# Constant matmuls in KDA's waits and around the norms, and half of KDA's output projection moved behind growing level 32

## The chip, the cores and the metric

One Trainium2 chip, all eight of its cores. Every core runs the same program on one of eight batch items; nothing is passed between cores. The metric is device microseconds (us) of the slowest core, over whole executions. A core has five engines that run programs of their own and meet at semaphores: TensorE (PE, matmuls; its weight loads are listed as PEld), VectorE (DVE), ScalarE (ACT), GpSimd (POOL) and SyncE (SP, which issues the transfers here). TensorE is granted one of two clocks, 1.2 or 2.4 GHz; the profile gives the mean granted clock of a stretch as a share of the full one (1.00 is 2.4 GHz throughout, 0.50 is 1.2).

## The reference

Each core has one item x of 256 tokens by 256 features, in float32. Two layers, each an attention and a mixture of experts, and after each of the four parts a layernorm:

```python
x = layernorm(x + KDA(x))       # 16 heads of 128, delta rule with decay, gated output
x = layernorm(x + MoE0(x))      # 8 experts of 512, silu-GLU, the best 2 of a token
x = layernorm(x + GQA(x))       # 16 query heads, 4 key heads of 16
x = layernorm(x + FFN1(x))      # a = MHA(layernorm(x)), 16 heads of 128; h = x + a;
                                # h + MoE1(layernorm(h)), 4 experts of 256, gelu
```

KDA is a recurrence over time: for each token the state S (128x128 a head) is decayed, `kv = k S`, `S += k ((v - kv) beta)`, and the output is `q S`. q, k and v come from projections, a causal convolution over four tokens, silu and a norm. The output is normed by head, gated by a fifth projection, and projected back to 256 features with Wo.

## The kernel before

The program of each engine is written out by hand, in the order in which it runs, and the engines wait for each other at semaphores. Each part of the model is a block (`kda_phase`, `expert_phase`, `gqa_phase`, `mha_phase`); at a block's end all engines meet at a barrier.

*KDA.* The recurrence is done in chunks of 128 tokens, two heads (a *pair*, four chunks) at a time; there are eight pairs. What a chunk's tokens do to each other is a triangular matrix I + N whose inverse is needed. The inverse T is grown from blocks of 2 tokens by joining blocks: `grow_x(n, l)` multiplies a block of N by T, ScalarE copies the product to X, `grow_t(n, l)` multiplies X by U (T turned), VectorE puts that into T and turns it again. The levels l = 0 to 5 join blocks of 2, 4, 8, 16, 32 and 64 tokens; the text calls them "growing 2" to "growing 64". Each step needs the one before, and up to growing 16 they work on 32 rows.

So that TensorE has work meanwhile, pass n of its loop (n from 0 to 6) grows the inverse of pair n and does its state and output, between pieces of pair m = n+1: projections (`project(m, p, e)`, p for q, k, v, gate and decay) and the eight products of k with k and q in blocks of 1 to 64 tokens (`gram(m, 0)` to `gram(m, 7)`), ahead of which GpSimd decays k (L251). `project_out(n - 1, e)` (L504 to 510) is the output projection of the pair before, head e: two matmuls of 256 columns, gathered in one PSUM bank over all pairs. Pair 7 is done alone, behind the loop. Before the change the middle of a pass is this:

```python
            grow_x(n, 2); project(m, 4, 0); project(m, 4, 1); grow_t(n, 2)
            grow_x(n, 3)
            ...
                project_out(n - 1, 0)
            grow_t(n, 3)
            grow_x(n, 4)
            ...
                project_out(n - 1, 1)
            keep_warm(pe, K, BG[0])
            grow_t(n, 4)
            grow_x(n, 5); gram(m, 0); keep_warm(pe, K, BQ); grow_t(n, 5); ...
```

*Constant matmuls.* `keep_warm` (L52 to 59) issues matmuls of the identity with ones into a PSUM bank that holds nothing at that time; by default 384 columns each (`blocks=3`). Nobody reads the result. The kernel before has 200 of them. They wait for nothing but their turn in TensorE's order.

*Weights of KDA.* SP's queue issues, in this order: the projection weights of pair n+1 (w_proj, 1 MB, and w_f), then, when `project_out` has done both halves of pair n-1 (semaphore `s_wo`, L508), w_out of pair n+1 into the buffer that this frees, then the projection weights of pair n+2. TensorE starts on those of pair n+2 in the same pass (`project(m + 1, 2, 0)`, v's projection).

*Norms.* Behind each part, VectorE takes mean and variance, ScalarE the inverse root, VectorE scales (L982), TensorE turns the result with four transposes (L994), VectorE and ScalarE copy them to xT, and the next part starts. `keep_warm` stands ahead of the transposes.

*MHA.* Eight steps of two heads. TensorE does the scores of step n, projections of q and k of the next, v of this one, turns the softmaxed probabilities (`turn_probs`, L1546), projects the output of step n-1 (`project_out`, L1564) and multiplies the turned probabilities with v (`mix`, L1554 and L1555). VectorE writes the probabilities (L1682); GpSimd writes the rotated q and k of the step behind (L1607). In the last step alone `project_out(n - 1)` stands ahead of `turn_probs(n)`.

Of the kernel before, what the change touches and what calls it, by code (L numbers as in the profile page):

```python
# [55 lines left out]
def keep_warm(pe, K, out, times=1, blocks=3):  # L56

    for _ in range(times):
        pe.matmul(out[:, 0:blocks * P], K["ident"], K["ones"].rearrange("p m i -> p (m i)")[:, 0:blocks * P], start=True, stop=True)  # L59


def kda_phase(nc, ctx, T, W, K):
# [14 lines left out]
    xT, xres, bank = T["xT"], T["xres"], T["bank"]  # L77
    LAST = PAIRS - 1
# [227 lines left out]
    def _(pe):  # L306
# [235 lines left out]
        for n in range(LAST):  # L542
            m = n + 1
            project(m, 1, 0); turn_k(n); project(m, 1, 1)
            grow_x(n, 0); project(m, 0, 0); grow_t(n, 0); project(m, 0, 1)
            grow_x(n, 1); project(m, 3, 0); grow_t(n, 1); project(m, 3, 1)
            grow_x(n, 2); project(m, 4, 0); project(m, 4, 1); grow_t(n, 2)
            grow_x(n, 3)
            if n == 0:
                keep_warm(pe, K, BG[0])  # L550
            else:
                project_out(n - 1, 0)
            grow_t(n, 3)
            grow_x(n, 4)
            if n == 0:
                keep_warm(pe, K, BG[0])
            else:
                project_out(n - 1, 1)
            keep_warm(pe, K, BG[0])
            grow_t(n, 4)  # L560
            grow_x(n, 5); gram(m, 0); keep_warm(pe, K, BQ); grow_t(n, 5); keep_warm(pe, K, BQ, 1, 2); k_sumsq(m); v_even(n)
            gram(m, 1); turn_v(m); state(n); gram(m, 2); read_state(n)
            if m < LAST:
                project(m + 1, 2, 0)
            gram(m, 3); v_odd(n)
            if m < LAST:
                project(m + 1, 2, 1)
            q_sumsq(n); gram(m, 4)
            output(n); gram(m, 5); gram(m, 6); o_sumsq(n); gram(m, 7); keep_warm(pe, K, BX, 1, 2)
        turn_k(LAST); keep_warm(pe, K, BV, 2)  # L570
        for l in range(GROW):
            grow_x(LAST, l)
# [10 lines left out]
        keep_warm(pe, K, BV, 4)  # L583
        for e in range(HEADS):
            project_out(LAST, e)

    @block.scalar
    def _(act):
# [518 lines left out]
def expert_phase(nc, ctx, T, K, W, name, experts, F, glu, slots, route, tail, lead=None, add_input=False, out=None):  # L1107
# [52 lines left out]
    @block.tensor  # L1160
    def _(pe):
        if lead is not None:
            keep_warm(pe, K, bank[7], 2)
            lead.turn(pe)
            pe.wait_ge(lead.copied, 2)

        def enter(e, f):
            s, i = e % SLOTS, e * FT + f
            if f == 0:
                pe.wait_ge(*landed[s].at(e // SLOTS, 48))  # L1170
            if i >= IN:
                pe.wait_ge(read.sem, i - IN + 1)
            for m in range(up):
                for k in range(2):
                    ins = pe.matmul(bank[i % IN][:, m * TB:(m + 1) * TB], w_in[s][:, m, k, f * P:(f + 1) * P], xT[:, k, :], start=(k == 0), stop=(k == 1))  # L1175
            ins.then_inc(s_in.sem, 1)

        def leave(e):
            s = e % SLOTS
            pe.wait_ge(*read.at(e, FT))  # L1180
            if e >= 2:
                pe.wait_ge(*s_add.at(e - 2, NT))
            for t in range(NT):
                o = down_of(e, t)
                for f in range(FT):
                    ins = pe.matmul(o, hid[e % 2][:, f, t * P:(t + 1) * P], w_dn[s][:, f, :], start=(f == 0), stop=(glu and f == FT - 1))  # L1186
                if not glu:
                    ins = pe.matmul(o, K["onerow"], b_dn[s][0:1, :], start=False, stop=True)  # L1188
                ins.then_inc(s_dn.sem, 1)

        logits(pe)
        for e in range(experts):
            for f in range(FT):
                enter(e, f)
                if e >= 1 and f == (FT - 1 if e == experts - 1 else 1):
                    leave(e - 1)
        leave(experts - 1)
        if out is None:
            keep_warm(pe, K, bank[7], 2)
            tail.turn(pe)  # L1200

    @block.scalar
    def _(act):
# [55 lines left out]
def gqa_phase(nc, ctx, T, K, W, tail, last):  # L1259
# [51 lines left out]
    def _(pe):  # L1311
# [59 lines left out]
        for t in range(NT):  # L1371
            for k in range(2):
                ins = pe.matmul(bank[3 + t][:, 0:D], encT[:, k, t * P:(t + 1) * P], wo[:, k, :], start=(k == 0), stop=(k == 1))
            ins.then_inc(s_out.sem, 1)
        keep_warm(pe, K, bank[7], 5)
        last.turn(pe)

    @block.scalar
    def _(act):
# [77 lines left out]
def mha_phase(nc, ctx, T, K, W, tail):  # L1457
# [45 lines left out]
    def _(pe):  # L1503
# [70 lines left out]
        for n in range(STEPS):  # L1574
            scores(n)
            if n < LAST:
                project_qk(n + 1, 1)
            if n + 2 <= LAST:
                project_qk(n + 2, 0)
            if n == 0:  # L1580
                keep_warm(pe, K, BPT[0], 2)
            if n >= 1:
                project_v(n)
            if n == LAST:
                project_out(n - 1)
                keep_warm(pe, K, BQK[0], 2)
            turn_probs(n)
            if n == LAST:
                keep_warm(pe, K, BQK[0])
            if 1 <= n < LAST:  # L1590
                project_out(n - 1)
            mix(n)
        keep_warm(pe, K, BQK[0])
        project_out(LAST)
        keep_warm(pe, K, BPT[0], 2)
        tail.turn(pe)

    @block.gpsimd
    def _(pool):
# [264 lines left out]
```

## Time and profile before

| | us |
|---|---|
| runs of the kernel before (median of three) | 590.27 (589.51 to 592.0) |
| the profiled execution | 590.19 |
| its span on the slowest core, core 5 | 588.4 |
| spans of cores 0 to 7 | 580.4, 577.6, 580.4, 587.0, 579.5, 588.4, 577.0, 586.0 |
| core 5: TensorE busy | 531.5 (90%) |
| VectorE, ScalarE, GpSimd busy | 357.3, 243.5, 141.3 |

The span runs from the first to the last instruction of a core; the execution's own time lies 1.8 us above the longest one. Instructions are named by the line of the kernel, the operation, and the tiles that it writes and reads. A row of TensorE can hold several matmuls of a line that follow each other, and each matmul counts twice in it (a constant of 384 columns shows as x2).

### The profile page before, as it was taken

The page shows a single profiled execution, that of the slowest core. Times are in us where ns is not written, and L with a number is a line of the kernel's source. Part 1 is how long each engine was busy: PE and PEld are TensorE (multiplying, and loading weights), DVE is VectorE, ACT ScalarE, POOL GpSimd, SP SyncE. Part 2 cuts the span into 40 slices and gives each one's busy share as a digit, 9 for nine tenths or more (in the row PEclk, how much of TensorE's full clock was granted, in tenths as well). Part 3 has the DMA queues.
Part 4 walks back from the last instruction along what each step waited for, and adds up shares of the span by engine and source line. Part 5 has one row for each costly group of instructions (what it writes and reads, how often), then busy time and mean ns, then how long its engine had stood idle before and what let it go on. Part 6 is the DMA issues. An engine that isn't in the chain of part 4 may idle for free. (4 is left out here: it accounts for less than half of the span.)

```text
span 588.4 us, 15306 instructions; the slowest of 8 cores (577.0 to 588.4 us)
## 1 busy us (share of the span) xinstructions
PE 531.5 (90%) x6224; PEld 396.7 (67%) x6224; DVE 357.3 (61%) x934; ACT 243.5 (41%) x636; POOL 141.3 (24%) x230
## 2 busy tenths in 40 slices
PE   6888988988989888889899799999899899998886
PEld 5656766767666666666656488888644578887663
DVE  1777567795777977779741354434423688886332
ACT  1616548375483756647432211111134133333331
POOL 1061450623606254251630000000000232222000
PEclk9989698997999999899999999999999999999999
DMA  7800001102011020200700325330089300000000
GB/s 216 230 28 4 2 3 28 75 3 100 2 56 47 3 100 2 101 1 4 234 3 2 112 105 197 124 107 1 1 300 314 100 1 2 1 0 1 1 2 18
DMA packets 24078, 38.71 MB, mean 66 GB/s; under 512 B 4420, under 2 KB 17480, under 8 KB 22344
## 3 DMA queue, kind: packets, MB, share of 16 engines
q1 hardware_dynamic: 24008, 37.73, 19.8%
q8 instruction: 50, 0.82, 0.6%
q14 instruction: 20, 0.16, 0.1%
HBM read 37.46 MB, written 0.26 MB: 64 GB/s over the span
## 5 line engine op out<-in xcount | busy, mean ns | idle before, releaser
L59 PE MATMUL psum<-table 128*128 128x384 f32 (+1 forms) x200 | 80.5, 509 | 2.1 <-PEq L52 2.1
L329 PE MATMUL psum<-xT,w_proj 128*128 128x256 f32 x256 | 70.6, 406 | 3.8 <-DMA w_proj<-in_Wqkvg 3.8
L1175 PE MATMUL psum<-xT,moe_w_in 128*128 128x256 f32 x288 | 65.9, 387 | 0.0
L1175 PEld LDWEIGHTS psum<-xT,moe_w_in 128*128 128x128 f32 x288 | 55.6, 194 | 8.4 <-issue 0.7
L329 PEld LDWEIGHTS psum<-xT,w_proj 128*128 128x128 f32 x256 | 47.1, 199 | 10.2 <-issue 4.4
L817 DVE TENSOR_TENSOR KQP<-KQP,tots 128x256 f32<-128x256 f32 x80 | 38.1, 516 | 17.1 <-PE psum L375 16.4
L251 POOL TENSOR_TENSOR KQ<-KQ,tots 128x128 f32<-128x128 f32 x80 | 42.4, 542 | 24.1 <-PE psum L375 21.1
L59 PEld LDWEIGHTS psum<-table 128*128 128x128 f32 x200 | 35.4, 199 | 16.8 <-issue 7.2
L1248 DVE SCALAR_TENSOR_TENSOR moe_th<-moe_th,psum 128x256 f32<-128x256 f32 x32 | 13.5, 421 | 41.7 <-ACT moe_th L1216 41.1
L1216 ACT ACTIVATE moe_th<-psum 128x256 f32<-128x256 f32 x32 | 12.3, 384 | 63.8 <-PE psum L1175 63.8
L1186 PE MATMUL psum<-moe_w_down,moe_hid 128*128 128x256 f32 x160 | 37.6, 383 | 1.1 <-ACT moe_hid L1220 1.1
L227 POOL TENSOR_TENSOR um<-um,ex 128x512 f32<-128x512 f32 x8 | 10.1, 1263 | 114.8 <-ACT um L629 114.8
L1607 POOL TENSOR_TENSOR mha_qk<-mha_turned,mha_crossed 128x256 f32<-128x256 f32 x32 | 23.2, 724 | 56.3 <-DVE mha_crossed L1665 56.3
L1186 PEld LDWEIGHTS psum<-moe_w_down,moe_hid 128*128 128x128 f32 x160 | 29.9, 190 | 7.0 <-issue 1.7
L1306 POOL MEMSET gqa_v<- 128x256 f32 x1 | 0.3, 311 | 124.1 <-POOLq L1764 124.1
L759 DVE SCALAR_TENSOR_TENSOR yv<-psum,conv_w,yv 128x255 f32<-128x255 f32 (+2 forms) x48 | 19.4, 473 | 16.0 <-ACT yv L592 16.0
L375 PEld LDWEIGHTS psum<-KQP,KQ 128*32 128x32 f32 x1280 | 15.9, 115 | 16.0 <-issue 11.8
L370 PE MATMUL psum<-KQP,KQ 128*32 128x64 f32 (+1 forms) x192 | 15.1, 239 | 11.1 <-POOL KQ L251 5.4
L370 PEld LDWEIGHTS psum<-KQP,KQ 128*32 128x32 f32 (+1 forms) x192 | 11.3, 117 | 18.9 <-issue 18.9
L375 PE MATMUL psum<-KQP,KQ 128*32 128x32 f32 x1280 | 21.3, 204 | 2.3 <-POOL KQ L251 1.6
L421 PEld LDWEIGHTS psum<-T,near_nl 32*32 32x32 f32 x1024 | 11.5, 106 | 17.1 <-issue 17.0
L1237 DVE SCALAR_TENSOR_TENSOR xres<-psum,comb,xres 128x256 f32<-128x256 f32 x24 | 10.6, 478 | 18.3 <-PE psum L1188 14.0
(274 smaller groups left out, 1119.1 us busy)
## 6 DMA issues: line engine op xcount, KB each, us to landing
w_proj<-in_Wqkvg SPq DMA_DIRECT2D x7, 1024.0 KB, 4.9
moe_w_in<-in_moe_gate SPq DMA_DIRECT2D x8, 512.0 KB, 3.8
moe_w_in<-in_moe_up SPq DMA_DIRECT2D x8, 512.0 KB, 4.8
moe_w_down<-in_moe_down SPq DMA_DIRECT2D x8, 512.0 KB, 6.0
w_out<-in_Wo SPq DMA_DIRECT2D x8, 256.0 KB, 2.7
mha_wq<-in_wq SPq DMA_DIRECT2D x1, 2048.0 KB, 9.7
mha_wk<-in_wk SPq DMA_DIRECT2D x1, 2048.0 KB, 15.7
mha_wv<-in_wv SPq DMA_DIRECT2D x1, 2048.0 KB, 23.4
```

The lines of the kernel that those rows point to most:

```text
L59: pe.matmul(out[:, 0:blocks * P], K["ident"], K["ones"].rearrange("p m i -> p (m i)")[:, 0:blocks * P], start=True, stop=True)
L251: pool.tensor_tensor(k, k, by, ALU.mult).then_inc(s_kr.sem, 1)
L329: ins = pe.matmul(head(bk, e), w_proj[n % 2][:, m, k, e * P:(e + 1) * P], xT[:, k, :], start=(k == 0), stop=(k == 1))
L370: ins = pe.matmul(o, k[:, t + j:t + j + h], kq[:, :, t + j + h:t + j + 2 * h], start=True, stop=True)
L375: ins = pe.matmul(o, k[:, t + j:t + j + 32], seconds, start=True, stop=True)
L759: dve.scalar_tensor_tensor(dst, src, tap_of(n, e, m, KC - 1 - j), dst, ALU.mult, ALU.add).then_inc(s_conv[m].sem, 1)
L817: dve.tensor_tensor(kq, kq, by, ALU.mult).then_inc(s_kq.sem, 1)
L1175: ins = pe.matmul(bank[i % IN][:, m * TB:(m + 1) * TB], w_in[s][:, m, k, f * P:(f + 1) * P], xT[:, k, :], start=(k == 0), stop=(k == 1))
L1186: ins = pe.matmul(o, hid[e % 2][:, f, t * P:(t + 1) * P], w_dn[s][:, f, :], start=(f == 0), stop=(glu and f == FT - 1))
L1216: act.activation(th[i % 2][:, :], bank[i % IN][:, 0:TB], ACT.Tanh, scale=0.5).then_inc(s_act.sem, 1)
L1248: dve.scalar_tensor_tensor(th[i % 2][:, :], th[i % 2][:, :], 1.0, bank[i % IN][:, 0:TB], ALU.add, ALU.mult).then_inc(s_g.sem, 1)
L1607: pool.tensor_tensor(qk[n % 2][:, h, m, :], turned[h][:, m, :], crossed[h][:, m, :], ALU.add).then_inc(s_rope.sem, 1)
```

## The change

Constant matmuls are added: in each of the seven passes of KDA one of 384 columns behind growing 8, one of 128 ahead of the first product of growing 32, one of 384 behind `gram(m, 5)`, and one of 128 behind `o_sumsq(n)`; one of 384 behind KDA's last projection; and one or two of 128 to 384 columns ahead of and behind the transposes of each norm that has them. `project_out(n - 1, 1)` moves from the place ahead of `grow_t(n, 4)`, growing 32's second and third products, to the place behind it; the constant that stood there stays (the code does the same with a constant in pass 0, which has no pair before). In MHA's step 6 `project_out(5)` moves ahead of `turn_probs(6)`.

```diff
             grow_x(n, 1); project(m, 3, 0); grow_t(n, 1); project(m, 3, 1)
-            grow_x(n, 2); project(m, 4, 0); project(m, 4, 1); grow_t(n, 2)
+            grow_x(n, 2); project(m, 4, 0); project(m, 4, 1); grow_t(n, 2); keep_warm(pe, K, BX)
             grow_x(n, 3)
             if n == 0:
                 keep_warm(pe, K, BG[0])
             else:
                 project_out(n - 1, 0)
-            grow_t(n, 3)
-            grow_x(n, 4)
+            grow_t(n, 3); keep_warm(pe, K, BX, 1, 1)
+            grow_x(n, 4); keep_warm(pe, K, BG[0]); grow_t(n, 4)
             if n == 0:
                 keep_warm(pe, K, BG[0])
             else:
                 project_out(n - 1, 1)
-            keep_warm(pe, K, BG[0])
-            grow_t(n, 4)
             grow_x(n, 5); gram(m, 0); keep_warm(pe, K, BQ); grow_t(n, 5); keep_warm(pe, K, BQ, 1, 2); k_sumsq(m); v_even(n)
...
-            output(n); gram(m, 5); gram(m, 6); o_sumsq(n); gram(m, 7); keep_warm(pe, K, BX, 1, 2)
+            output(n); gram(m, 5); keep_warm(pe, K, BX); gram(m, 6); o_sumsq(n); keep_warm(pe, K, BX, 1, 1); gram(m, 7); keep_warm(pe, K, BX, 1, 2)
...
             project_out(LAST, e)
+        keep_warm(pe, K, BV)
...
         if lead is not None:
-            keep_warm(pe, K, bank[7], 2)
+            keep_warm(pe, K, bank[7], 3)
             lead.turn(pe)
+            keep_warm(pe, K, bank[7], 1, 2)
...
         if out is None:
             keep_warm(pe, K, bank[7], 2)
+            keep_warm(pe, K, bank[7], 1, 2)
             tail.turn(pe)
+            keep_warm(pe, K, bank[7], 1, 2)
...
-        keep_warm(pe, K, bank[7], 5)
+        keep_warm(pe, K, bank[7], 6)
         last.turn(pe)
+        keep_warm(pe, K, bank[7], 1, 2)
...
+            if n >= LAST - 1:
+                project_out(n - 1)
             if n == LAST:
-                project_out(n - 1)
                 keep_warm(pe, K, BQK[0], 2)
             turn_probs(n)
             if n == LAST:
                 keep_warm(pe, K, BQK[0])
-            if 1 <= n < LAST:
+            if 1 <= n < LAST - 1:
                 project_out(n - 1)
             mix(n)
         keep_warm(pe, K, BQK[0])
         project_out(LAST)
         keep_warm(pe, K, BPT[0], 2)
+        keep_warm(pe, K, BPT[0], 1, 2)
         tail.turn(pe)
+        keep_warm(pe, K, BPT[0], 1, 2)
```

TensorE's order in a pass of KDA (n from 1), from the first product of growing 16 (L421) to that of growing 64 (L412); L508 is `project_out`, L59 a constant. Before:

```order
L421 MATMUL psum<-T,near_nl 32x16 x16
L508 MATMUL psum<-w_out,on 128x256 x2
L440 MATMUL psum<-X,U 32x16 x16
L416 MATMUL psum<-T,far_n 32x32 x8
L508 MATMUL psum<-w_out,on 128x256 x2
L59 MATMUL psum<-table 128x384
L445 MATMUL psum<-X,U 32x32 x4
L450 MATMUL psum<-U,X 32x32 x8
L412 MATMUL psum<-T,far_n 64x64 x4
```

After:

```order
L59 MATMUL psum<-table 128x384
L421 MATMUL psum<-T,near_nl 32x16 x16
L508 MATMUL psum<-w_out,on 128x256 x2
L440 MATMUL psum<-X,U 32x16 x16
L59 MATMUL psum<-table 128x128
L416 MATMUL psum<-T,far_n 32x32 x8
L59 MATMUL psum<-table 128x384
L445 MATMUL psum<-X,U 32x32 x4
L450 MATMUL psum<-U,X 32x32 x8
L508 MATMUL psum<-w_out,on 128x256 x2
L412 MATMUL psum<-T,far_n 64x64 x4
```

The second half of the projection now stands behind growing 32's products (L445, L450) and ahead of growing 64; constants stand ahead of growing 16 and of growing 32.

TensorE's order in MHA's step 6, from v's projection on. Before:

```order
L1523 MATMUL psum<-mha_wv,xT 128x256 x4
L1546 MATMUL psum<-table,mha_probs 128x128 x6
L1564 MATMUL psum<-mha_wo,mha_oT 128x256 x4
L1554 MATMUL psum<-mha_probs_turned,mha_v 128x256
L1555 MATMUL psum<-mha_probs_turned,mha_v 128x128
```

After (the lines of the file have moved by 3):

```order
L1526 MATMUL psum<-mha_wv,xT 128x256 x4
L1567 MATMUL psum<-mha_wo,mha_oT 128x256 x4
L1549 MATMUL psum<-table,mha_probs 128x128 x6
L1557 MATMUL psum<-mha_probs_turned,mha_v 128x256
L1558 MATMUL psum<-mha_probs_turned,mha_v 128x128
```

The output projection of step 5 and the transposes of the probabilities have changed places.

TensorE's order from KDA's end, over the barrier (two branches), to the router's logits of MoE 0. Before:

```order
L508 MATMUL psum<-w_out,on 128x256 x4
L1756 UNCONDITIONAL_BRANCH
L1160 UNCONDITIONAL_BRANCH
L59 MATMUL psum<-table 128x384 x2
L994 MATMUL psum<-table,xres 128x128 x4
L1037 MATMUL psum<-r_wr,xT 128x8 x4
```

After:

```order
L508 MATMUL psum<-w_out,on 128x256 x4
L59 MATMUL psum<-table 128x384
L1762 UNCONDITIONAL_BRANCH
L1159 UNCONDITIONAL_BRANCH
L59 MATMUL psum<-table 128x384 x3
L993 MATMUL psum<-table,xres 128x128 x4
L59 MATMUL psum<-table 128x256
L1036 MATMUL psum<-r_wr,xT 128x8 x4
```

One constant more stands ahead of the barrier, one more behind it, and one of 256 columns between the transposes and the logits.

## Rows read from the trace of the kernel before

**Rows 1.** Each core's span and mean granted clock; three of the eight.

```profile
core 5: 588.4 us, clock 0.966
core 6: 577.0 us, clock 0.986
core 7: 586.0 us, clock 0.966
```

**Rows 2.** Busy time by stretch, core 5: three passes, all seven.

```profile
core 5: us, PE busy (x) PEld busy (x) DVE busy (x) ACT busy (x) POOL busy (x), PEclk, DMA share, GB/s
46.70:85.93 39.23, 34.74 (x624) 25.83 (x623) 26.60 (x68) 21.63 (x54) 11.91 (x22) 0.87 0.01 2
85.93:121.62 35.69, 32.32 (x627) 23.63 (x626) 27.50 (x70) 21.42 (x54) 14.00 (x24) 0.95 0.12 43
159.31:194.33 35.02, 30.92 (x627) 22.82 (x626) 27.52 (x70) 21.42 (x54) 14.02 (x24) 1.00 0.13 44
46.70:298.48 251.78, 223.90 (x4367) 165.08 (x4366) 190.99 (x481) 149.90 (x378) 95.54 (x160) 0.95 0.13 45
```

**Rows 3.** The same view of core 6: seven passes, MoE 0's start, GQA.

```profile
43.92:288.73 244.81, 216.53 (x4368) 158.90 (x4366) 190.48 (x481) 149.69 (x378) 95.45 (x160) 0.99 0.15 46
325.95:337.31 11.36, 11.36 (x56) 10.12 (x57) 7.37 (x32) 3.42 (x7) 0.00 (x0) 1.00 0.69 222
414.05:441.29 27.24, 26.29 (x126) 12.30 (x126) 7.69 (x26) 12.30 (x32) 1.41 (x3) 1.00 0.96 326
```

**Rows 4.** The same view of core 7: MoE 0's start, GQA.

```profile
327.03:341.84 14.81, 14.81 (x56) 12.81 (x57) 7.54 (x32) 3.42 (x7) 0.00 (x0) 0.76 0.62 189
418.58:447.50 28.92, 27.98 (x125) 13.04 (x126) 7.68 (x26) 12.30 (x32) 1.41 (x3) 0.94 0.93 294
```

**Rows 5.** The same view of core 5, part of a disturbed pass.

```profile
241.80:245.20 3.40, 3.40 (x19) 2.01 (x11) 1.14 (x2) 3.30 (x8) 1.05 (x1) 0.50 0.00 1
```

**Rows 6.** Order of time, TensorE, core 5, a pass at full clock.

```profile
start us, us, engine line op out<-in xcount [idle before <-releaser]
204.18 0.44 PE L421 MATMUL psum<-T,near_nl 32*32 32x16 f32 x32 [0.84 <-DVE T L879]
...
207.83 0.81 PE L59 MATMUL psum<-table 128*128 128x384 f32 x2
209.16 0.34 PE L445 MATMUL psum<-X,U 32*32 32x32 f32 x5 [0.52 <-ACT X L666]
...
210.07 0.65 PE L412 MATMUL psum<-T,far_n 64*64 64x64 f32 x8 [0.31 <-DVE T L887]
...
217.55 1.03 PE L329 MATMUL psum<-xT,w_proj 128*128 128x256 f32 x4
...
224.43 0.96 PE L370 MATMUL psum<-KQP,KQ 128*32 128x64 f32 x16 [0.78 <-POOL KQ L251]
```

**Rows 7.** The same view, ScalarE, the same pass.

```profile
208.85 0.26 ACT L666 ACTIVATE X<-psum 128x128 f32<-128x128 f32 x1
...
211.73 0.38 ACT L668 ACTIVATE X<-psum 64x256 f32<-64x256 f32 x1
```

**Rows 8.** The same view, core 1, MHA's step 6 and what follows.

```profile
529.34 0.88 PE L1546 MATMUL psum<-table,mha_probs 128*128 128x128 f32 x6 [1.55 <-DVE mha_probs L1682]
530.05 1.89 PE L1564 MATMUL psum<-mha_wo,mha_oT 128*128 128x256 f32 x8
530.91 0.72 POOL L1607 TENSOR_TENSOR mha_qk<-mha_turned,mha_crossed 128x256 f32<-128x256 f32 x1 [2.42 <-DVE mha_crossed L1665]
533.09 0.22 PE L1536 MATMUL psum<-mha_tri,mha_ident 128*128 128x128 bf16 x1
```

**Rows 9.** The same view, core 6, TensorE between KDA and MoE 0.

```profile
322.58 1.53 PE L59 MATMUL psum<-table 128*128 128x384 f32 x4 [2.09 <-PEq L52]
324.62 0.87 PE L994 MATMUL psum<-table,xres 128*128 128x128 f32 x4 [0.51 <-DVE xres L982]
```

**Rows 10.** The same view, SP's queue, core 5, the pass of rows 6.

```profile
208.96 0.43 SPq L199 DMA_DIRECT2D w_f<-in_Wf  x1
```

**Rows 11.** DMA issues over the passes, median us to landing: core 5, core 7.

```profile
w_f<-in_Wf SPq DMA_DIRECT2D x5, 128.0 KB, 5.0
...
w_f<-in_Wf SPq DMA_DIRECT2D x5, 128.0 KB, 7.5
```

## The prediction

> **What bounds the kernel now.** I read the spans and granted clocks of the eight cores first, then the same stretches on slow and fast cores, then the order of time around the waits that the change fills, and last the queue of SP, since a step that frees a buffer is moved. All cores run the same program, yet core 5 takes 588.4 us, core 7 586.0 and core 6 577.0, at mean clocks of 0.966, 0.966 and 0.986 [rows 1]. The page calls TensorE busy for 90% of the span, so a us at half clock falls on the engine that sets the pace.
>
> The stretches tell where. A pass over two heads of KDA takes 35.02 us at a clock of 1.00 (2.4 GHz); other passes of core 5 take 35.69 and 39.23 us at mean clocks of 0.95 and 0.87 [rows 2]. So one visit to 1.2 GHz costs 0.7 to 4.2 us, by where it strikes and how long it lasts. Core 5's seven passes take 251.78 us, core 6's 244.81 [rows 2, 3]: 7.0 of the 11.4 us between the two, and the other 4.4 lie behind the norms. Core 7 loses nearly all its 9.0 us there: 14.81 us against 11.36 from the router's logits to MoE 0's first down projection, 28.92 against 27.24 over GQA [rows 3, 4], that is 3.5 and 1.7, and 3.8 in what is left.
>
> Before the clock fell TensorE had done little full-width work: the 3.4 us from 241.80 on core 5 were granted 0.50 [rows 5], and in the same part of a full-clock pass it runs products of 32 rows that grow the inverse, with waits of 0.84 us ahead of growing 16, 0.52 within growing 32, 0.31 ahead of growing 64 [rows 6]. Later in the pass 0.78 us are lost ahead of the gram of 32 [rows 6].
>
> **The change part by part.** A constant matmul of 384 columns costs about 0.7 us (two show 1.53 us, one 0.81 [rows 6, 9]); 128 and 256 columns are by that 0.25 and 0.5, estimates.
>
> *Constants in KDA's waits.* Each of seven passes gets 0.7 us where 0.84 are idle, 0.25 ahead of growing 32, 0.7 where 0.78 are idle, and 0.25 ahead of the last gram: 1.9 us a pass, 13 us in all. At full clock I cost it at 0, since each piece is about as long as its wait or shorter, and what ends the waits (VectorE's update of T, GpSimd's decayed k) doesn't wait for a constant. Were none of it covered, it would cost 13 us; at half clock a constant doubles and sticks out by 0.5, which is in the price of a fall. It can also gain, by holding the clock.
>
> *The moved half of the output projection, on TensorE.* Four 256-column matmuls take 1.89 us [rows 8], the moved two half of that, 0.95. They stood ahead of the second product of growing 32, which waits in any case for ScalarE's copy of X, from 208.85 to 209.11 [rows 7]; TensorE goes on at 209.16 [rows 6]. Nothing of the change is ahead of that copy on ScalarE, so 209.16 stays, and the wait in front of it grows from 0.52 to about 1.5 us. Now the two stand in front of growing 64, which started at 210.07 [rows 6], and push it to 210.5. Its product, 0.65 us, is there at 211.1, and its copy starts on ScalarE at 211.73 anyway [rows 7]: 0.6 us are left, and at full clock the pass stays at 35.0.
>
> So the thin place ahead of growing 16 is filled, and a new one opens 3 us behind it, with the projection right after. I expect fewer falls, not none; one of them there costs 0.7 to 4.2 [rows 2], and I take 1.7, as the projection and the constant after it take 0.95 + 0.7 us more at half clock. With two such falls a core keeps 3 to 4 us. Core 5, with 7.0 over core 6, gains 4.0; a core with few falls now, as core 7, loses 1.5.
>
> The Trainium skill, page "TensorE: Matmul & The Clock Gate", section "Why this matters for your kernels", warns of long idle gaps between bursts of matmuls as what drops the clock. All waits here are far shorter than what it has in mind, so by it the constants in KDA gain nothing, and core 5 would come out 4.0 us higher. The trace disagrees: core 5 was granted 0.50 from 241.80 with waits of under 1 us ahead of it [rows 5, 6].
>
> *The moved half, on SP's queue.* SP waits for this half's end before it loads the next but one w_out, and the weights of the next but one pair are queued behind that. The last of them was issued at 208.96 [rows 10]. The half ended just before 208; now it ends at about 209.5 + 0.95 + 0.2 = 210.6, so the issue moves by 2.6 us to 211.6. TensorE uses the weights in the same pass, at 217.55 [rows 6], and they take 5.0 us to land on core 5 but 7.5 on core 7 [rows 11]. On core 5 they are there at 216.6, hidden with 1.0 to spare. On core 7 they land at 219.1 instead of 216.5, so TensorE stands for 1.5 us, with the grams of the pass behind it in order and VectorE and GpSimd waiting for those. It happens in five passes (the pairs 3 to 7). Ends 0 and 7.7 us; I take 1.1 a pass, 5.5, since cores that wait for it also spread their transfers.
>
> *Around the norms.* Behind KDA TensorE is idle 2.09 us until the next phase begins, then come two constants, a wait of 0.51, four transposes [rows 9] and the copies to xT. A constant in the barrier, a third one after it (at most 0.2 over its wait) and one of 256 columns behind the transposes cost nothing I can see at full clock, and up to 2 us at half. At the other norms the waits are of the same kind. The gain: core 7 has 3.5 + 1.7 + 3.8 = 9.0 to give, I take 8.0; core 5 4.4, I take 3.4. Ends 0 and all of it.
>
> *MHA's last step but one.* TensorE waits 1.55 us for the probabilities, turns them, runs the projection of the step before (1.89) and then mixes [rows 8]. Now the projection fills that wait. Mixing goes on as soon as ScalarE has copied the turned probabilities, and the scores of the last step, at 533.09 before, are held by GpSimd's last rotated tile, 530.91 + 0.72 = 531.63 [rows 8]. Gain 533.09 - 531.7 = 1.4 us on every core; ends 1.0 and 1.5. The rest of the phase follows it.
>
> **The sum.** Core 5: 588.4 - 4.0 - 3.4 - 1.4 = 579.6. Core 7: 586.0 + 1.5 + 5.5 - 8.0 - 1.4 = 583.6, the new slowest. The profiled execution took 590.19 us, 1.8 more than its span: 585.4. That execution stands at the median of the runs (590.27, from 589.51 to 592.0).
>
> **The rivals.** *The weights are never late.* If they land in 5.0 us on all cores, core 7 comes to 578.1 and core 5 to 579.6, and the slowest of eight, with one short fall more (0.7), to 580.3 + 1.8 = 582.1. For it: five transfers of core 5 take 5.0. Against: those of core 7 take 7.5 as a median, on the same program.
>
> *The constants don't hold the clock around the norms,* because transposes and barrier leave too little between them. Then core 7 stays at 586.0 + 1.5 + 5.5 - 1.4 + 1.8 = 593.4, and with the weights in time at 587.9: about no change. Against it: core 6 passes the same norm undisturbed, 11.36 us [rows 3], so the stretch is close to holding even without them.
>
> *Slower.* The weights are late on a core that also keeps its falls. On core 5 with KDA as now and transfers as on core 7: 588.4 + 7.7 - 3.4 - 1.4 + 1.8 = 593.1; and where the wait for them lets the clock fall once more a pass (0.7 each), 596.6. It decides from 1.6 us of waiting a pass on such a core, above which the gains of norms and MHA are eaten. For it: a stall of TensorE in front of the grams is a thin place of its own. Against: by the time of 217.55 full-width projections stand on both sides.
>
> **How the numbers follow.** Forecast 0.55, by its own terms from 582.5 to 588; weights in time 0.20; constants in vain 0.14; slower 0.11. The range takes in the first rival with falls as on core 6, 579, and reaches to the middle of the last two, 592. Faster by over 0.5% (about what a measurement of this kernel can tell from no change) means below 587.3: the first rival and three quarters of the forecast, 0.61. Within 0.5%: the rest of the forecast and most of the constants in vain, 0.27. Slower, over 593.2: 0.12.
>
> **What would show it.** At full clock passes of 35.0 us on cores whose weights land in 5 us, and longer ones, with TensorE waiting for w_proj or w_f ahead of the second gram or third, where they land in over 6.5. A wait of 1.5 us, ended by ScalarE, within growing 32, and half-clock stretches that begin 3 us later in the pass. MoE 0's 11.36 and GQA's 27.24 us on nearly all cores. MHA shorter by 1.4 where its clock is full. I am wrong if no core waits for weights (then it is 582), if passes at full clock are longer without such a wait (a constant sticks out), or if the norms' stretches stay apart.

## The result, and the profile after

The changed kernel takes 620.44 us (median of four runs, the fastest of them 618.45) against 590.82 of the kernel before, with a ratio of 1.0488, 95% interval 1.0435 to 1.0542. It is slower by 4.9%; the forecast was 585.4, from 579 to 592. In some executions of most kernels here one die runs at a lower clock: the median above takes one such in (643.67 us), the ratios and times below leave them out, but all runs of one kernel (the one constant ahead of growing 16) and the profile of another (full-width work behind the wait) are of this kind.

The spans and clocks of the cores, changed kernel (answering [rows 1]; the other cores lie between 611.7 and 618.0):

```profile
core 0: 620.2 us, clock 0.910
...
core 5: 604.5 us, clock 0.936
```

All cores are longer, and the mean clock went down. Busy time by stretch shows where. Core 5, changed kernel (columns as in [rows 2]): its first two passes of KDA, a later one, and the half-clock stretch that this later one holds, with the stretches at either side:

```profile
45.26:80.63 35.37, 32.79 (x632) 23.23 (x631) 26.04 (x68) 21.53 (x54) 11.73 (x22) 1.00 0.01 3
80.63:116.04 35.41, 33.22 (x636) 23.98 (x635) 27.51 (x70) 21.43 (x54) 14.02 (x24) 1.00 0.12 43
197.94:238.89 40.95, 38.98 (x636) 28.33 (x635) 27.72 (x70) 21.53 (x54) 14.02 (x24) 0.83 0.10 38
199.10:213.10 14.00, 12.43 (x321) 8.45 (x322) 11.80 (x33) 11.07 (x26) 1.48 (x3) 1.00 0.01 2
213.10:226.80 13.70, 13.70 (x162) 10.67 (x153) 6.42 (x15) 4.79 (x14) 4.55 (x7) 0.50 0.28 106
226.80:238.90 12.10, 11.70 (x163) 8.43 (x163) 8.39 (x22) 4.93 (x14) 6.83 (x15) 1.00 0.02 4
```

A pass without a fall takes 35.4 us, a pass with one 40.95, and the fall is 13.7 us long (10.2 in three first passes). (A *fall* is a stretch at half clock that begins within a pass; a pass runs from one transposing of k, L389, to the next.) The first two passes of core 5 are the only ones without: 54 of the 56 passes of the eight cores have a fall, 14.4 to 15.3 us in (16.8 in those three). The kernel before has 22 falls in its 56 passes: 16 that begin about 12 us in and last 3.4, and 6 that begin 17.5 us in and last 6.8 or 10.2.

In front of that place stands the new wait. TensorE of core 5 in order of time, within growing 32, first in the undisturbed pass, then in the later one:

```profile
95.45 0.34 PE L445 MATMUL psum<-X,U 32*32 32x32 f32 x5 [1.38 <-ACT X L665]
...
95.97 1.13 PE L508 MATMUL psum<-w_out,on 128*128 128x256 f32 x4
97.03 0.68 PE L412 MATMUL psum<-T,far_n 64*64 64x64 f32 x8
...
212.76 0.34 PE L445 MATMUL psum<-X,U 32*32 32x32 f32 x5 [1.38 <-ACT X L665]
...
213.40 2.07 PE L508 MATMUL psum<-w_out,on 128*128 128x256 f32 x4
```

The wait is the same in both. In the later pass the moved half behind it takes 2.07 us instead of 1.13: the clock has fallen there. The idle time ahead of two products, growing 16's first (L421) and growing 32's second (L445), tells the exchange in two rows each (TensorE by line over KDA; the last column is the idle time before the line, with its releaser). Kernel before, core 5 (all eight pairs, but the idle time is that of the seven passes):

```profile
L421 PE MATMUL psum<-T,near_nl 32*32 32x16 f32 x1024 | 14.3, 180 | 7.1 <-DVE T L879 7.1
L445 PE MATMUL psum<-X,U 32*32 32x32 f32 x64 | 3.5, 194 | 2.8 <-ACT X L666 2.8
```

and the changed kernel, core 0 (its seven passes):

```profile
L421 PE MATMUL psum<-T,near_nl 32*32 32x16 f32 x896 | 12.3, 180 | 1.2 <-DVE T L878 1.2
L445 PE MATMUL psum<-X,U 32*32 32x32 f32 x56 | 4.4, 239 | 9.7 <-ACT X L665 9.7
```

Ahead of growing 16 the idle time went from 7.1 to 1.2 us, ahead of growing 32's second product from 2.8 to 9.7. TensorE as a whole waits less than before (35.41 - 33.22 = 2.2 us in an undisturbed pass, against 35.02 - 30.92 = 4.1 in [rows 2]), but in one piece of 1.38.

Outside KDA the change did most of what it should. Core 0, from the router's logits to MoE 0's first down projection, and GQA; core 1, MHA (answering [rows 3, 4] and [rows 8]):

```profile
370.10:381.45 11.35, 11.35 (x56) 10.12 (x57) 7.36 (x32) 3.41 (x7) 0.00 (x0) 1.00 0.81 267
458.21:485.44 27.23, 26.29 (x126) 12.31 (x127) 7.68 (x26) 12.29 (x32) 1.41 (x3) 1.00 0.90 284
...
490.81:584.05 93.24, 92.06 (x482) 77.88 (x483) 68.84 (x160) 31.96 (x106) 24.80 (x34) 1.00 0.01 1
```

All eight cores have 11.4, 27.2 and 93.2 us there; before, MoE 0's start took 11.4 to 14.9, GQA 27.2 to 28.9, MHA 94.4 to 97.2. Not so behind the norm between MHA and MoE 1: four of the eight cores fall there for 3.4 or 6.8 us, as four did before. In MHA's step 6, core 1:

```profile
566.20 1.89 PE L1526 MATMUL psum<-mha_wv,xT 128*128 128x256 f32 x8
567.92 1.89 PE L1567 MATMUL psum<-mha_wo,mha_oT 128*128 128x256 f32 x8
569.65 0.87 PE L1549 MATMUL psum<-table,mha_probs 128*128 128x128 f32 x6
570.85 0.67 PE L1557 MATMUL psum<-mha_probs_turned,mha_v 128*128 128x256 f32 x2 [0.33 <-ACT mha_probs_turned L1639]
...
572.23 0.22 PE L1539 MATMUL psum<-mha_tri,mha_ident 128*128 128x128 bf16 x1
```

The wait of 1.55 us ahead of the transposes [rows 8] is gone, and one of 0.33 behind them is left.

The slowest cores of the two kernels, stage by stage: core 0 now against core 5 then starts its passes 0.8 us later, its seven passes take 285.4 against 251.8 (+33.6), MoE 0's start -1.7, GQA -1.7, MHA -1.1, the part behind MHA +1.9 (a fall of 6.8 us behind its norm), the rest even: 31.8, the difference of the spans, 620.2 and 588.4.

### The profile page after: what moved, and what is told of

It reads as the page before. It is cut to its first block and busy times, and to the rows that moved or that the text cites. A ratio compares the mean times of both kernels' runs of the same rounds, so it can differ in the third digit from the quotient of the medians.

```text
span 620.2 us, 15454 instructions; the slowest of 8 cores (604.5 to 620.2 us)
## 1 busy us (share of the span) xinstructions
PE 582.3 (94%) x6298; PEld 430.7 (69%) x6298; DVE 358.5 (58%) x934; ACT 244.0 (39%) x636; POOL 141.6 (23%) x230
## 5 line engine op out<-in xcount | busy, mean ns | idle before, releaser
L59 PE MATMUL psum<-table 128*128 128x384 f32 (+2 forms) x274 | 112.9, 515 | 1.4 <-PEq L52 1.4
L59 PEld LDWEIGHTS psum<-table 128*128 128x128 f32 x274 | 48.9, 206 | 21.2 <-issue 9.8
L816 DVE TENSOR_TENSOR KQP<-KQP,tots 128x256 f32<-128x256 f32 x80 | 37.8, 512 | 18.5 <-PE psum L375 17.5
L375 PEld LDWEIGHTS psum<-KQP,KQ 128*32 128x32 f32 x1280 | 16.8, 123 | 16.1 <-issue 13.6
L508 PE MATMUL psum<-w_out,on 128*128 128x256 f32 x64 | 23.5, 504 | 0.3 <-DVE on L905 0.3
L375 PE MATMUL psum<-KQP,KQ 128*32 128x32 f32 x1280 | 21.9, 212 | 1.6 <-POOL KQ L251 1.0
L251 POOL TENSOR_TENSOR KQ<-KQ,Pm 128x128 f32<-128x128 f32 x16 | 10.6, 679 | 49.3 <-PE psum L375 49.3
L421 PEld LDWEIGHTS psum<-T,near_nl 32*32 32x32 f32 x1024 | 11.4, 107 | 14.8 <-issue 14.8
## 6 DMA issues: line engine op xcount, KB each, us to landing
mha_wk<-in_wk SPq DMA_DIRECT2D x1, 2048.0 KB, 16.8
```

The costliest lines, as they stand in the source:

```text
L251: pool.tensor_tensor(k, k, by, ALU.mult).then_inc(s_kr.sem, 1)
L375: ins = pe.matmul(o, k[:, t + j:t + j + 32], seconds, start=True, stop=True)
L508: ins = pe.matmul(BW[:, t * D:(t + 1) * D], on[:, e * TB + t * P:e * TB + (t + 1) * P], w_out[n % 2][:, e, :], start=(n == 0 and e == 0 an ...
L816: dve.tensor_tensor(kq, kq, by, ALU.mult).then_inc(s_kq.sem, 1)
```

## The experiments

**Theory W**: the wait of 1.38 us within growing 32, which opens because the half no longer stands there, drops the clock in nearly every pass. **Rivals**: the added constants do it (C); the late place of the half does it (B).

The profile beside each time is one execution, so falls are counted over 56 passes, eight cores by seven. The kernel before took 592 to 601 us in the first four's company, 595 to 599 in the next four's, 592 to 599 in the last four's.

### The half back in its place

```diff
-            grow_x(n, 4); keep_warm(pe, K, BG[0]); grow_t(n, 4)
+            grow_x(n, 4)
             if n == 0:
                 keep_warm(pe, K, BG[0])
             else:
                 project_out(n - 1, 1)
+            keep_warm(pe, K, BG[0])
+            grow_t(n, 4)
```

> The changed kernel with one part undone: the second half of KDA's output projection stands ahead of growing 32's second product again; all constants stay. Theory W (the wait for ScalarE's copy within growing 32, 1.38 us in the changed kernel since the half no longer fills it, is what drops TensorE's clock in every pass): that wait shrinks to about 0.4 us, passes take 35.0 to 35.4 us at full clock instead of 40.94, the half-clock stretches of 13.7 us that begin 14.4 to 15.3 us into a pass are gone, and the time is 578 to 587. Rival C (the added constants do it: they shift or lengthen the pass, wherever the half stands): passes of about 40.9 remain and the time stays near 620. Rival S (the half's later end holds SP's queue): SP's issue goes back by 2.6 us, but TensorE waits for no weights in the changed kernel's traces, so by it nothing changes.

590.1 to 594.7 us, a ratio of 0.992 (0.979 to 1.006) to the kernel before. Core 1, a pass and all seven:

```profile
79.09:114.07 34.98, 33.13 (x635) 24.07 (x634) 27.52 (x70) 21.43 (x54) 14.03 (x24) 1.00 0.13 44
43.93:289.00 245.07, 230.19 (x4423) 166.15 (x4422) 190.54 (x481) 149.69 (x378) 95.22 (x160) 1.00 0.14 46
```

The wait is back at 0.52 us. The falls of 13.7 us are gone with all constants in place, which ends C. At full clock the constants cost nothing: 34.98 us, with TensorE busy 33.13 of them instead of 30.92. But 12 of 56 passes still fall 16.7 to 17.9 us in, for 6.8 or 10.2 us, and the time came out above the 578 to 587 that I expected.

### The move alone

The kernel before, with the reverse of the diff above and nothing else.

> The kernel before with one edit: the second half of KDA's output projection moved behind growing 32's second product; no constant added anywhere, MHA and norms as before. Theory W: the wait within growing 32 is 1.4 us, most passes fall to half clock some 14 to 15 us in for 10 us or more, passes take 39 to 41 us, time 605 to 630. Rival C (constants do it): passes as in the kernel before, 35.0 to 39.2, time 588 to 593.

621.5 us. Core 6, the wait, the pass that holds it, and its half-clock part:

```profile
142.82 0.47 PE L445 MATMUL psum<-X,U 32*32 32x32 f32 x5 [1.38 <-ACT X L664]
...
143.63 2.07 PE L508 MATMUL psum<-w_out,on 128*128 128x256 f32 x4
```

```profile
127.99:168.94 40.95, 36.72 (x628) 27.09 (x626) 27.73 (x70) 21.52 (x54) 14.02 (x24) 0.83 0.10 38
142.90:156.40 13.50, 13.50 (x156) 10.54 (x160) 5.92 (x13) 4.86 (x15) 4.51 (x6) 0.50 0.29 108
```

53 of 56 passes fall, six of them already some 12 us in, for 17.1 us. The move alone makes the whole loss; the constants neither make nor mend it.

### The wait filled, by halves and in full

In full, with as many columns as the half has:

```diff
-            grow_x(n, 4); keep_warm(pe, K, BG[0]); grow_t(n, 4)
+            grow_x(n, 4); keep_warm(pe, K, BG[0], 2, 2); keep_warm(pe, K, BG[0]); grow_t(n, 4)
```

> The changed kernel with the moved half left where the change puts it, and two constants of 256 columns more in its old place, as many columns as the half has. Theory W: the wait within growing 32 shrinks from 1.38 to about 0.4 us, passes take 35.4 us at full clock, half-clock stretches 14 to 15 us into the pass are gone, time 578 to 588; the upper end if cores whose w_proj and w_f land in over 6.5 us wait 0.5 to 1.3 us for them in each of five passes, which the changed kernel's passes of 40.9 us hide. Rival B (it is the late place of the half, behind the wait, that matters, by pushing growing 64 and what follows): passes of about 40.9 remain, time near 620. Rival C (constants do it): 40.9 or longer, 620 or more.

With one of the two constants (`keep_warm(pe, K, BG[0], 1, 2)`):

> The changed kernel with one constant of 256 columns in the half's old place, half of what the filled kernel had: TensorE's wait within growing 32 should be about 0.95 us, between 1.38 (a fall of 13.7 us in nearly every pass) and 0.52 (none). Theory W by degrees (the longer the wait, the more passes fall): some passes fall 14 to 17 us in, others run at 35.4 us; slowest core at 585 to 605. Rival T (all or nothing near the full wait): no falls, 576 to 588. Rival K (any wait over the 0.52 of the kernel before is enough): passes of 40.9 on nearly all cores, about 620.

587.1 us filled (twice; a ratio of 0.984, 0.968 to 1.001, to the kernel before), 587.7 and 588.9 half filled (0.989, 0.979 to 1.000). The wait in the filled kernel and in the half filled one, both core 7:

```profile
96.12 0.34 PE L445 MATMUL psum<-X,U 32*32 32x32 f32 x5 [0.52 <-ACT X L665]
...
107.86 2.07 PE L329 MATMUL psum<-xT,w_proj 128*128 128x256 f32 x4 [2.77 <-DMA w_f<-in_Wf]
```

```profile
132.26 0.34 PE L445 MATMUL psum<-X,U 32*32 32x32 f32 x5 [0.95 <-ACT X L665]
```

At 0.52 us none of 56 passes falls ahead of 25 us in, at 0.95 one does, at 17: in this arrangement a step between 0.95 and 1.38, not a slope (nearly T). Three and eight more falls begin later than 25 us in, all but three of them in or behind a wait for weights. B is out, since the half stands as late as in the changed kernel. The first fence shows the other thing that I had forecast: TensorE waits 2.77 us for w_f. That pass took 41.2 us, with a fall of 6.8 us that begins in the wait. Five of the eight cores wait for weights, 1.1 to 3.7 us over all their passes (in the half filled kernel all eight, 1.4 to 4.0). In the changed kernel none does: its weights have time, since its passes are slow.

### SP's order

The filled kernel, with w_out of pair n (its wait and its load as they were) issued behind the projection weights of pair n+1:

```diff
-        for n in range(PAIRS):
-            if n >= 1:
-                pair_weights(n)
+        def out_weights(n):
             if n >= 2:
                 sp.wait_ge(*s_wo.at(n - 2, HEADS))
...
+        for n in range(PAIRS + 1):
+            if 1 <= n < PAIRS:
+                pair_weights(n)
+            if n == 0:
+                out_weights(0)
+            elif n >= 2:
+                out_weights(n - 1)
```

> The changed kernel with its wait within growing 32 filled (two constants of 256 columns, as in the run before), and SP's order changed: w_out of pair n is issued behind the projection weights of pair n+1, so these no longer queue behind the wait for the projection's second half. Theory Q (the passes of 37 to 41 us that the filled kernel still had on some cores, with TensorE waiting 2.8 us for w_f, come from the half's late end through SP's queue): all passes take 35.4 us on all cores, no wait of TensorE for w_proj or w_f, seven passes 246 to 248 us, time 576 to 583. Rival L (transfers of that chip are slow for another reason and come late wherever they are issued): single passes of 37 to 41 remain, time 585 to 600.

582.7 and 584.2 us. No fall in 56 passes, no row in which TensorE waits for w_proj or w_f, seven passes 246.7 to 249.2 us on all cores (246.8 to 254.1 without the reorder). The weights for the pass that core 7 begins at 81.5 us are issued at 55.0, a pass earlier; in the filled kernel those for the same pass, begun at 81.2, at 98.3. Theory Q holds: the weights were late through the half's place, by SP's queue. This run was on another chip than the filled kernel, which leaves room for L; two runs of the early copy below, on one chip, close it: with SP's old order four cores wait 0.7 to 2.1 us for w_f, with the new one none.

### The half back, with constants behind growing 32

```diff
             keep_warm(pe, K, BG[0])
-            grow_t(n, 4)
+            grow_t(n, 4); keep_warm(pe, K, BG[0], 2, 2)
```

> The changed kernel with the half back in its old place and two constants of 256 columns behind growing 32's second product instead, where the change puts the half. As many columns on both sides of growing 32 as in the filled kernel, but SP's queue goes on as in the kernel before. Theory W with Q (the clock falls for want of full-width work around growing 32; the weights come late by the moved half alone): passes 35.4 us, half-clock stretches 17 to 18 us into a pass, that the run with the half back still had, are gone, no wait for weights; time 576 to 583. Rival G (those stretches come from growing 64 and the narrow grams behind it, which this leaves as they were): some passes of 37.7 and 39 us remain, time 583 to 592.

583.7 to 585.2 us, a ratio of 0.980 (0.974 to 0.986) to the kernel before: faster than both kernels of this case, though a little above the 576 to 583 that I expected. Core 7, a pass and all seven:

```profile
115.22:150.76 35.54, 34.15 (x639) 24.75 (x638) 27.64 (x70) 21.43 (x54) 13.94 (x24) 1.00 0.15 43
44.19:291.20 247.01, 236.76 (x4452) 170.98 (x4450) 190.83 (x481) 149.69 (x378) 95.12 (x160) 1.00 0.15 46
```

No fall in 56 passes, and on seven cores no wait for weights. G falls with it: full-width work behind growing 32 also stops the falls that began 17 us in. The constants cost 0.4 to 0.6 us a pass (35.4 to 35.6 against 34.98), and the slowest core's span becomes 581.9. Some passes here are 0.1 to 1.8 us longer without a fall, with TensorE idle where the profile names no releaser; that stays open.

### The wait removed at its source

ScalarE's copy of X stood behind a table load (1.28 us) and a softplus (0.63).

```diff
+            copy_x(n, 4)
             act.preload_act_table_set("natural_log_exp_and_others")
-            softplus(m); copy_x(n, 4); place_u(n); k_square(m); decay(m); copy_x(n, 5); q_square(m); k_norms(m)
+            softplus(m); place_u(n); k_square(m); decay(m); copy_x(n, 5); q_square(m); k_norms(m)
```

> The changed kernel with one move on ScalarE: the copy of X within growing 32 goes ahead of a table load and the softplus of the next pair's decay, behind which it stands in both kernels. It takes away the wait without any more columns. Theory W (the idle time itself drops the clock): TensorE's wait ahead of growing 32's second product goes from 1.38 to under 0.3 us, the stretches of 13.7 us are gone, a pass takes 34.0 to 34.6 us at full clock, time 568 to 586 (the upper end by waits for weights). Rival M (what the stretch lacks is columns of full-width work, and waiting or narrow products are alike): passes still fall 13 to 15 us in, 39 us or more, time over 605.

With SP's new order as well:

> The early copy together with SP's order of the first of these runs. Theories W and Q: passes of 34.0 to 34.6 us on all cores, no wait for weights, seven passes 238 to 243 us, time 566 to 577, faster than both kernels of the case. Rival M: passes of 39 us or more, over 605. A third outcome is that the copy's old place hid a later bound (GpSimd's excess and decay, whose softplus now comes 0.3 us later): passes of 35 us without falls, about 575 to 580.

And with the copy within growing 64 (`copy_x(n, 5)`) put ahead of the square of k too:

> The kernel with the early copy and SP's new order, and the copy of X within growing 64 put ahead of the square of k on ScalarE too. The run with the early copy alone had its wait moved from growing 32 (1.38 us) to growing 64 (1.10 us, ended by ScalarE), and its falls with it, from 14.5 to some 20 us into the pass. Theory W: that wait goes to under 0.2 us, so the falls at 18 to 20 us are gone, a pass takes 34.0 to 34.8 us, seven passes 238 to 243 us, time 567 to 577. Rival P (the wait is handed on once more, to a product that waits for GpSimd's or VectorE's decay): passes of 35 us and short falls later in the pass, 578 to 588.

585.2 to 588.4, 585.4 and 587.0, 586.3 to 587.9 us; the first has a ratio of 0.985 (0.979 to 0.991) to the kernel before, the last 0.986 (0.976 to 0.997). The first of them, core 6, from growing 32 to growing 64:

```profile
133.07 0.34 PE L445 MATMUL psum<-X,U 32*32 32x32 f32 x5
...
137.66 0.67 PE L454 MATMUL psum<-U,X 64*64 64x64 f32 x8 [1.10 <-ACT X L667]
```

and the last, core 0, one step further on:

```profile
102.38 0.71 PE L467 MATMUL psum<-vt,U 128*128 128x128 f32 x4 [1.27 <-DVE U L899]
```

The falls of 13.7 us go without a column added, so M is out for them: idle time does it. But the wait is handed on, to growing 64 (1.10 us), then to VectorE's update of U (1.27), and the falls go with it: 28 of 56 passes fall 18.1 to 20.7 us in, then 33 of 56 at 20.2 to 21.9. These last 3.4 us, a few 6.8, and cost 1.0 to 1.2 or 2.8. A pass without one takes 35.1 and 35.4 us, not 34.0: each earlier copy only moved the idle time along. P was right. SP's new order took away the waits for w_f here, but not the falls (29 of 56 passes). So pieces of 1.10, 1.27 and 1.38 us were followed by falls in 28, 33 and 53 or 54 of 56 passes, each in another place; one of 0.95, in the place of the 1.38, by one. The length of the piece is not all of it, as the next run shows.

### Full-width work behind the wait

The changed kernel, with `keep_warm(pe, K, BG[0], 4)` directly behind the moved half: four constants of 384 columns a pass.

> The changed kernel with four constants of 384 columns more directly behind the moved half (some 3.4 us at full clock, 6 at half), the wait of 1.38 us ahead of it left as it is. It asks what sets the length of a fall. Theory R (a fall lasts until enough full-width work has followed; in the changed kernel that comes only with the next pair's projections, 25 to 28 us into the pass): the falls still begin 14 to 15 us in, but last 3.4 to 7 us instead of 13.7. A pass is then some 38.8 us without a fall and 40.5 to 42 with one, the slowest core at 600 to 630. Rival F (a fall has its length by the wait ahead of it): 13.7 us and more, passes of 45 us, over 640.

602.6 us. Core 6, the wait and what follows it, a pass without a fall, one with, and its half-clock part:

```profile
98.49 0.34 PE L445 MATMUL psum<-X,U 32*32 32x32 f32 x5 [1.38 <-ACT X L666]
...
99.02 1.13 PE L508 MATMUL psum<-w_out,on 128*128 128x256 f32 x4
99.98 2.74 PE L59 MATMUL psum<-table 128*128 128x384 f32 x8
```

```profile
83.66:121.53 37.87, 35.95 (x644) 25.58 (x642) 27.32 (x70) 21.43 (x54) 14.05 (x24) 1.00 0.17 40
197.53:237.22 39.69, 37.50 (x644) 26.40 (x643) 27.52 (x70) 21.43 (x54) 14.04 (x24) 0.96 0.15 39
213.40:216.80 3.40, 3.40 (x8) 1.99 (x7) 2.02 (x4) 1.47 (x4) 1.89 (x3) 0.51 0.26 75
```

The same wait, but falls of 3.4 or 6.8 us instead of 13.7: R in its number. Its reason was only half right: in the changed kernel it isn't the next pair's projections that end a fall. On core 5 the fall of the pass from 156.99 ends at 185.8, and the first of them starts after that:

```profile
184.91 0.66 PE L375 MATMUL psum<-KQP,KQ 128*32 128x32 f32 x32
185.50 0.83 PE L473 MATMUL psum<-Ss,KQP 128*128 128x128 f32 x4
186.16 1.03 PE L329 MATMUL psum<-xT,w_proj 128*128 128x256 f32 x4
```

TensorE was busy for all of such a fall: in that of the pass from 197.94, 4.6 of its 13.7 us went to products of 256 and 384 columns (the half and two constants, with other work between them), 3.3 to products of 128 columns and 128 rows, the rest to smaller products and sums of one column. And only 15 of 56 passes of the run have a fall, which neither R nor F said. So the wait opens the door, and what stands directly behind it decides how long the clock stays down, and also how often it falls at all.

### One constant, and the rest of the change

The kernel before, with `keep_warm(pe, K, BX)` behind `grow_t(n, 2)`, ahead of growing 16:

> The kernel before with one edit: the constant of 384 columns behind growing 8, in the wait of 0.84 us ahead of growing 16. Theory W: the falls that begin 12.0 to 12.7 us into a pass of the kernel before (15 of its 56 passes, 0.7 to 1.2 us each) are gone; those of 7 and 10 us that begin 17 us in stay, so the time moves little, 584 to 591. Rival Z (a constant there only delays the fall to the next thin place): as many falls as before, later and longer, 590 to 600.

The changed kernel with KDA as before:

> The changed kernel with KDA's passes as in the kernel before: what is left of the change is the constants around the norms and MHA's step 6. Theory N (those constants hold the clock whatever KDA does): 11.36 us from logits to MoE 0's first down projection and 27.2 over GQA on all eight cores, MHA 93.2 instead of 94.4, and the slowest core at its KDA of the kernel before (251.8 or 252.8 us over seven passes) gives 584 to 587. Rival D (the norms' stretches were kept in the changed kernel only because its KDA ended at another point of the clock's rhythm): some cores still show 13 to 15 and 28.9 us there, time 587 to 591.

With the one constant no pass falls at 12 us (16 of 56 before), as W said; 11 fall at 16.7 to 17.9 us, for 6.8 or 10.2, where 6 did in the kernel before. So Z isn't out: the constant may have handed some falls on to that place. Its fastest run was 591.3 us, about the 592.1 of the kernel before beside it, so no gain is shown. With KDA as before (589.8 and 596.4 us, ratio 0.994, 0.973 to 1.016) all eight cores keep 11.36, 27.2 and 93.2 us outside KDA. Core 7, the slowest:

```profile
346.12:357.47 11.35, 11.35 (x56) 10.12 (x57) 7.37 (x32) 3.42 (x7) 0.00 (x0) 1.00 0.62 219
434.23:461.47 27.24, 26.29 (x126) 12.31 (x127) 7.68 (x26) 12.30 (x32) 1.41 (x3) 1.00 0.95 316
```

So N holds and D does not for those three stretches: their constants work whatever KDA does (behind MHA four cores fall here too). That the time is still no better is KDA's doing: that core spent 263.5 us in its seven passes, the best one 244.7. Three passes of this run, on cores 4, 6 and 7, take 40.8 us: their falls begin 11.8 to 11.9 us in and last 17.1, so KDA as it was before can have long falls too.

## Why the prediction was wrong

**The step that failed** is in the moved half: "I expect fewer falls, not none; one of them there costs 0.7 to 4.2 [rows 2], and I take 1.7 ... With two such falls a core keeps 3 to 4 us." The mechanism was named: the place, the releaser (ScalarE's X), the wait (1.5 forecast, 1.38 measured), the half-clock stretches some 3 us later. The two sizes were off. Count: five on core 5 and seven on each other core, not two. Price: 40.95 - 35.4 = 5.5 us, not 1.7, above the upper end that I had from [rows 2]. Over the seven passes that made +41.4 us on core 7, where I wrote +7.0, weights included, and +22.0 on core 5, where I wrote -4.0. I took "the projection right after" for what would end a fall soon, and priced a fall as this half and "the constant after it" at half clock. In the kernel before, the two do stand together: in the pass of 35.69 us the fall begins at 98.40, with the half, and ends after 3.4 us, with the constant (TensorE, core 5):

```profile
98.45 2.07 PE L508 MATMUL psum<-w_out,on 128*128 128x256 f32 x4
100.32 1.49 PE L59 MATMUL psum<-table 128*128 128x384 f32 x2
```

But the change puts that constant ahead of the wait, and what follows the half is growing 64's first product and a gram. With 2.7 us of constants directly behind the half, falls lasted 3.4 or 6.8 us; without them, 13.7.

The trace could have warned me. The pass of 39.23 us in [rows 2] has its fall 17.6 us in, as growing 64's second product starts, for 10.2 us; the one of 35.69 has it at 12.5, as the second half starts, for 3.4. I read them as one price with a spread. In that trace they are two places with two prices, and the change puts the long wait between the constant and the half. Even the cheap place isn't always cheap: in the run with KDA as before three falls from there lasted 17.1 us.

I also set the rule of long gaps aside and looked for no other. The Trainium skill, page "TensorE: Matmul & The Clock Gate", section "A second HAM failure mode: psum-queue depth-cycling", tells of a kernel in which short idle pieces between groups of matmuls made the clock go up and down, each time at a cost. The runs agree: with a piece of 1.38 us 53 of 56 passes fell (the move alone), with 0.52 none did there (the filled kernel).

**"at full clock the pass stays at 35.0"**: 35.4. The half took 1.06 us, not 0.95, and the 0.6 us of slack that I saw at the copy of X on ScalarE weren't there, since between growing 64's two products TensorE has a gram (0.46) and a constant (0.91) of its own to do, and waited only 0.21 for that copy.

**Constants in the waits of KDA at no cost**: right, 34.98 us with the half back in its place.

**Weights late through SP's queue**: right as a mechanism, not for this kernel. In slow passes they are hidden; at full clock they cost core 7 of the filled kernel 3.7 us of waiting over its passes, where I took 5.5, and three cores nothing.

**Norms**: right at MoE 0 and GQA, not behind the norm between MHA and MoE 1, where four cores still fall. Core 7 became 9.1 us shorter behind its passes, where I wrote 8.0 for the norms and 1.4 for MHA. **MHA**: right in kind, 1.1 us; the copy of the turned probabilities still costs a wait of 0.33.

**The rivals**: none of them is what happened. The slower one had the sign, by another mechanism (weights that are late on cores that keep their falls), and its 596.6 is far below 620.

## What to carry to other kernels

Before you move work out of a wait on TensorE, ask how long the wait becomes in one piece, and what stands right behind it: 1.4 us of idle time a pass in small pieces let the clock fall in no pass (35.54 - 34.15, the half back with constants on both sides), while one piece of 1.38, with the half alone and then small products behind it, cost 5.5 us a pass. Small pieces are no safeguard by themselves: the half back without the constants behind growing 32 still had 12 falls in 56 passes. Price a clock fall by its place, from many passes that fell there, not by a mean. A constant matmul is free where it fills a wait and can hold the clock on both sides of it, so fill the longest piece first, and count falls over all cores and passes, since one execution's slowest core is a matter of chance.

## What I had not expected of the hardware

The falls repeat. Once a core of the changed kernel has fallen, every later pass of its loop falls too, from the second on in the same place to some 0.3 us, and takes 40.9 to 41.1 us (the last 39.2 to 40.6); core 5 escaped for two passes and was then caught as well. The kernel with the move alone settles at the same 40.95 us on all cores, with other work in its passes. With shorter falls (full-width work behind the wait) the repeating stops: 15 of 56. I measured that they repeat, not why.
